# Grouped-query attention interleaved with the next chunk's projections, and transposes written as products with the identity

### What is the reference?

```python
xq = (x @ wq + bq).reshape(B, S, 32, 32)
xk = (x @ wk + bk).reshape(B, S, 8, 32)
xv = (x @ wv + bv).reshape(B, S, 8, 32)
q, k = _rope(xq, cos, sin), repeat(_rope(xk, cos, sin), 4)
v = repeat(xv, 4)
scores = einsum('bqhd,bkhd->bhqk', q, k) / sqrt(32)
out = einsum('bhqk,bkhd->bqhd', softmax(scores), v).reshape(B, S, 1024)
...
h = h + _L0_attn_ref(_layernorm(h), ...)   # 32 heads, causal, with rope and an output projection
...
h = h + _L1_attn_ref(_layernorm(h), ...)   # 4 heads, sigmoid scores, no softmax
...
h = h + _L3_attn_ref(_layernorm(h, axis=-1), L3_attn_wq, ...)
h = h + _L3_ffn_ref(_layernorm(h, axis=-1), ...)
```

### Which lines change?

First, each `pe.transpose` in the kernel becomes `turn`, an ordinary float32 product with the identity. Second, the grouped-query layer no longer finishes the projections of a chunk before its attention: the projections of the first chunk run alone, then the attention of chunk c is issued with the pieces of the projections of chunk c + 1 between its steps, by a fixed list `sched`, on every engine; the attention of the last chunk runs alone. Projections then use one bank (7) and rope, mean, variance and V transposes one (0); attention's transposes use one (5) instead of two, the product with V one (6). Rope is now two multiplications on GpSimd (cosine, sine) and two float32 products that sum in PSUM, where it was one multiplication on GpSimd, one product and two more steps on VectorE. Its high part is written by ScalarE, its low part by VectorE. The arrays of q, k, V and x are kept twice.

```diff
+        def turn(pe, out, x, unit):
+            return pe.matmul(out, x, unit, start=True, stop=True)
...
-                    mm = pe.transpose(PS[0:S, 5 + u % 2, j * S:(j + 1) * S], s_buf[g % SB][:, j, u, :],
+                    mm = turn(pe, PS[0:S, 5 + u % 2, j * S:(j + 1) * S], s_buf[g % SB][:, j, u, :],
                                       const("ident", S)[:, 0:S])
...
+        g_ps, r_ps = PS[:, 7, 0:CT], PS[:, 0, 0:CT]
+        pt_ps, o_ps = PS[0:S, 5, 0:QT * S], PS[:, 6, 0:QT * S]
+        fill = []
+        for m in range(NQ7):
+            fill += [("gemm", m, i) for i in range(4)]
+            if 1 <= m <= NR7:
+                fill.append(("rope", m - 1, 0))
+            if m == 3:
+                fill.append(("mean", 0, 0))
+            if m == 7:
+                fill.append(("var", 0, 0))
+        fill += [("turn", 0, 0), ("turn", 1, 0)]
+        cost = dict(gemm=0.68, rope=0.9, mean=0.45, var=0.45, turn=0.85)
...
+        def project_p(pe, d, p, what, m, i):
+            if what == "gemm":
...
+                        pe.wait_ge(QA.sem, QA.at(f"ev{m - 1}", d))
+                for k in (2 * i, 2 * i + 1):
+                    for w_part, x_part in ((0, 0), (0, 1), (1, 0)):
+                        mm = pe.matmul(g_ps, w[:, k, w_part, f * P:f * P + P], xs[p][:, x_part, k, :],
...
+            elif what == "rope":
+                r_free(pe, what, m, d)
+                pe.wait_ge(QG.sem, QG.at(f"sin{m}", d))
+                pe.matmul(r_ps, ident, tcos[m % 2], start=True, stop=False)
+                pe.matmul(r_ps, const("rotate"), tsin[m % 2], start=False, stop=True).then_inc(QP.done(f"rope{m}"), 1)
...
             def _(pe):
-                with pe.Fori(0, NC) as c:
-                    for m in range(NQ7 + 2):
...
-                    for g in range(GROUPS + LAG):
...
+                for what, m, i in fill:
+                    project_p(pe, 0, 0, what, m, i)
+                def attend(c, slot, more):
+                    for i in range(GROUPS + TAIL):
+                        g = i - TAIL
+                        for k in range(6):
+                            if k == 0 and i < GROUPS:
...
+                            if g >= 0 and 1 <= k <= 4:
...
+                            if g >= 0 and k >= 2:
...
+                            if more:
+                                for what, m, part in sched[6 * i + k]:
+                                    project_p(pe, c + 1, 1 - slot, what, m, part)
+                with pe.Fori(0, NC - 2, 2) as even:
+                    for slot in range(2):
+                        attend(even + slot, slot, True)
+                attend(NC - 2, 0, True)
+                attend(NC - 1, 1, False)
```

More of the change, by code:

```diff
@@ L970, in _ @@
                             for k in range(KT):
-                                mm = pe.transpose(PS[0:S, 5 + k // 4, k % 4 * P:k % 4 * P + P],
+                                mm = turn(pe, PS[0:S, 5 + k // 4, k % 4 * P:k % 4 * P + P],
                                                   vT[:, k, b * S:(b + 1) * S], ident)
@@ L1255, in _ @@
                     for f in range(2):
-                        mm = pe.transpose(PS[:, 1, f * HDH:(f + 1) * HDH], rows[x][:, f * P:(f + 1) * P],
+                        mm = turn(pe, PS[:, 1, f * HDH:(f + 1) * HDH], rows[x][:, f * P:(f + 1) * P],
                                           const("ident", HDH)[:, 0:HDH])
@@ L1824, in build @@
         units = list(enumerate(units))
+        NQ7, NR7, TAIL = 12, 10, 2
+        o = W_AT + KT * D + 2 * KT * 256
+        q0_at, k0_at, vT7, raw_at = o, o + CW, words(o + CW + 2 * CT, 2, CT), o + CW + 4 * CT
+        assert raw_at + 2 * CT <= STAGE_AT
+        q1_at, k1_at = STAGE_AT, STAGE_AT + CW
+        s3_at = k1_at + 2 * CT
+        assert s3_at + 3 * GH * S <= STAGE_AT + SLOTS * STAGE_W
+        o = STAGE_AT + SLOTS * STAGE_W
+        v7 = [words(o + i * CB * 256, CB, 256, rows=S) for i in range(2)]
@@ new lines, in build @@
+        o += 2 * CB * 256
+        tcos = [words(o + i * CT, CT) for i in range(2)]
+        tsin = [words(o + (2 + i) * CT, CT) for i in range(2)]
+        o += 4 * CT
+        pt7 = [words(o + i * QT * S, QT * S, rows=S) for i in range(2)]
+        o += 2 * QT * S
+        mx7 = [words(o + 16 * i, GH, rows=S) for i in range(3)]
+        sum7 = [words(o + 48 + 16 * i, GH, rows=S) for i in range(3)]
+        assert o + 96 <= XS1_AT
+        raw = [words(raw_at + i * CT, CT) for i in range(2)]
+        qs7 = [parts(at, KT, CT) for at in (q0_at, q1_at)]
@@ new lines, in build @@
+        ks7 = [parts(at, 2, CT) for at in (k0_at, k1_at)]
+        s7 = [words(s3_at + i * GH * S, QT, QT, S, rows=S) for i in range(3)]
+        g_ps, r_ps = PS[:, 7, 0:CT], PS[:, 0, 0:CT]
[9 more added lines that the diff above has]
+                fill.append(("var", 0, 0))
@@ new lines, in build @@
+        fill += [("turn", 0, 0), ("turn", 1, 0)]
+        cost = dict(gemm=0.68, rope=0.9, mean=0.45, var=0.45, turn=0.85)
+        gaps = []
+        for i in range(GROUPS + TAIL):
+            tail = i >= TAIL
+            gaps += [0.75 if i < GROUPS else 0.0] + ([0.45, 0.75, 0.75, 0.75, 0.3] if tail else [0.0] * 5)
+        whole = sum(gaps) + sum(cost[x] for x, _, _ in fill)
+        sched, at, now = [], 0, 0.0
+        for j, piece in enumerate(gaps):
+            now += piece
+            here = []
+            while at < len(fill) and (now < whole * (j + 1) / len(gaps) or j == len(gaps) - 1):
+                here.append(fill[at])
+                now += cost[fill[at][0]]
+                at += 1
+            sched.append(here)
@@ new lines, in build @@
+        assert at == len(fill)
+        r_before, last = {}, ("turn", 1)
+        for what, m, _ in fill:
+            if what != "gemm":
+                r_before[what, m] = last
+                last = (what, m)
+        QP, QA = Steps(sem("projection_tensor_steps")), Steps(sem("projection_scalar_steps"))
+        QV, QG = Steps(sem("projection_vector_steps")), Steps(sem("projection_gpsimd_steps"))
+        QP.layer([f"{x}{m}" for x, m, i in fill if x in ("rope", "turn") or (x == "gemm" and i == 3)])
@@ L1825, in build @@
+        QA.layer([y for x, m, i in fill for y in
+                  ([f"ev{m}"] if (x, i) == ("gemm", 3) else [f"hi{m}"] if x == "rope" else
+                   [f"vt{m}"] if x == "turn" else [])])
+        QV.layer([f"lo{m}" for m in range(NR7)])
+        QG.layer([f"{x}{m}" for m in range(NR7) for x in ("cos", "sin")])
         ln_open(LN_BY_VECTOR)
@@ L1828, in build @@
         WV.layer([f"lo{u}" for u, _ in units], 1)
[L1829 to L1836, removed]
@@ L1837, in build @@
-        G.layer([f"rc{m}" for m in range(NR7)] + [f"norm{g}" for g in range(GROUPS)])
-        pe_names = []
-        for m in range(NQ7 + 2):
-            pe_names += ([f"qkv{m}"] if m < NQ7 else []) + ([f"rot{m - 2}"] if 2 <= m < NR7 + 2 else [])
-        pe_names.append("Vt0")
-        for g in range(GROUPS + LAG):
-            pe_names += ([f"S{g}"] if g < GROUPS else []) + (value_names(g - LAG) if g >= LAG else [])
-        PE.layer(pe_names)
+        V.layer([x for i in range(GROUPS + 3) for x in
+                 ([f"ctx{i - 3}"] if i >= 3 else []) + ([f"sum{i - 1}", f"rcp{i - 1}"] if 0 < i <= GROUPS else [])
+                 + ([f"max{i}", f"mask{i}"] if i < GROUPS else [])])
@@ new lines, in build @@
+        AC.layer([x for i in range(GROUPS + TAIL) for x in
+                  ([f"pt{i - TAIL}_0", f"pt{i - TAIL}_1"] if i >= TAIL else []) + ([f"exp{i}"] if i < GROUPS else [])
+                  + ([f"pt{i - TAIL}_2", f"pt{i - TAIL}_3"] if i >= TAIL else [])])
+        G.layer([f"norm{i}" for i in range(GROUPS)])
+        PE.layer([x for i in range(GROUPS + TAIL) for x in
+                  ([f"S{i}"] if i < GROUPS else [])
+                  + ([f"{x}{i - TAIL}_{u}" for x, u in (("P", 0), ("P", 1), ("O", 0), ("P", 2), ("O", 1), ("P", 3),
+                                                        ("O", 2), ("O", 3))] if i >= TAIL else [])])
@@ new lines, in round_before, with r_free @@
+        def round_before(e, steps, name, d):
+            if not (isinstance(d, int) and d == 0):
+                e.wait_ge(steps.sem, steps.prev(name, d))
+        def r_free(pe, what, m, d):
+            who, k = r_before[what, m]
+            if who == "rope":
+                pe.wait_ge(QV.sem, QV.at(f"lo{k}", d))
+            elif who == "mean":
+                pe.wait_ge(LV.sem, LV.at("center", d))
+            elif who == "var":
+                pe.wait_ge(LV.sem, LV.at("n1", d))
+            elif (what, m) == ("rope", 0):
+                round_before(pe, QA, f"vt{k}", d)
+            else:
+                pe.wait_ge(QA.sem, QA.at(f"vt{k}", d))
@@ new lines, in project_p @@
+        def project_p(pe, d, p, what, m, i):
+            if what == "gemm":
+                w, f = (w_q, m) if m < KT else (w_k, m - KT) if m < NR7 else (w_v7, m - NR7)
+                if i == 0:
+                    if m == 0:
```

(240 more changed lines are left out.)

6 lines of the change are left out of this document (3 added, 3 removed).

### Where does the old version spend its time?

One profiled execution on the slowest core, in us unless ns is written; L12 is line 12 of the kernel. 1 busy time (PEld: TensorE's weight loads), 2 busy tenths in 40 slices (PEclk: granted clock), 3 DMA queues, 4 the chain that ended last, 5 costly groups with the idle time before them and its releaser, 6 DMA issues. The chain is left out here.

```text
span 5188.1 us, 86777 instructions
## 1 busy us (share of the span) xinstructions
PE 4036.1 (78%) x34338; PEld 3182.7 (61%) x34338; DVE 3360.4 (65%) x3435; ACT 1437.2 (28%) x2628; POOL 1246.1 (24%) x670
## 2 busy tenths in 40 slices
PE   0379888998888978865766676668978888887888
PEld 0267666776666768754444454445767777775666
DVE  8764546545455654466999999995666556664444
ACT  1432223212221113212444444441022222222000
POOL 2321323213230000001555565550012111220000
PEclk9788777887778988777999999989976677667999
DMA  0410000000020000000000000001010000002000
GB/s 24 156 57 26 26 18 10 26 26 26 18 99 17 0 0 0 9 0 37 34 34 33 34 33 34 33 7 64 0 49 2 2 1 2 2 2 78 18 18 26
DMA packets 18205, 140.07 MB, mean 27 GB/s; under 512 B 3772, under 2 KB 4424, under 8 KB 6504
## 3 DMA queue, kind: packets, MB, share of 16 engines
q1 hardware_dynamic: 17896, 135.48, 6.7%
HBM read 109.65 MB, written 24.76 MB: 26 GB/s over the span
## 5 line engine op out<-in xcount | busy, mean ns | idle before, releaser
L325 PE MATMUL banks<-arena 128*128 128x260 bf16 x4864 | 1358.4, 279 | 185.7 <-DVE arena L379 99.5
L326 PE MATMUL banks<-arena 128*128 128x260 bf16 x4864 | 1348.9, 277 | 0.0
L327 PE MATMUL banks<-arena 128*128 128x260 bf16 x4864 | 1348.3, 277 | 0.0
L1559 POOL TENSOR_TENSOR arena<-arena 128x1040 f32<-128x1040 f32 x256 | 629.3, 2458 | 1317.5 <-POOLq L1487 889.6
L1657 PE MATMUL banks<-arena 128*128 128x260 f32 x2048 | 569.2, 427 | 221.4 <-DVE arena L1592 220.6
L325 PEld LDWEIGHTS banks<-arena 128*128 128x128 bf16 x4864 | 476.0, 98 | 292.1 <-issue 156.6
L1657 PEld LDWEIGHTS banks<-arena 128*128 128x128 f32 x2048 | 406.6, 207 | 381.3 <-DVE arena L1592 316.5
L1580 DVE TENSOR_TENSOR_SCAN arena<-banks,arena 128x1040 f32<-128x1040 f32 x256 | 591.7, 2311 | 8.3 <-issue 5.0
L326 PEld LDWEIGHTS banks<-arena 128*128 128x128 bf16 x4864 | 482.8, 99 | 123.8 <-issue 14.5
L1620 ACT ACTIVATE banks<-arena 128x256 f32<-128x256 f32 x1024 | 425.8, 463 | 375.3 <-DVE arena L1580 375.3
L327 PEld LDWEIGHTS banks<-arena 128*128 128x128 bf16 x4864 | 474.9, 98 | 83.1
(11 more groups left out here) (232 smaller groups left out, 5294.7 us busy)
## 6 DMA issues: line engine op xcount, KB each, us to landing
arena<-bc_scratch SPq DMA_DIRECT2D x8, 4160.0 KB, 13.7
arena<-h_scratch SPq DMA_DIRECT2D x16, 1040.0 KB, 4.9
arena<-in_qkv_w SPq DMA_DIRECT2D x12, 1024.0 KB, 4.9
h_scratch<-arena SPq DMA_DIRECT2D x1, 8320.0 KB, 22.4
out_h<-arena SPq DMA_DIRECT2D x8, 1040.0 KB, 3.9
arena<-in_base_w SPq DMA_DIRECT2D x8, 1024.0 KB, 8.0
h_scratch<-arena SPq DMA_DIRECT2D x7, 1040.0 KB, 4.6
arena<-h_scratch SPq DMA_DIRECT2D x1, 7280.0 KB, 21.3
```

Source lines behind the costliest of these rows:

```text
L325: pe.matmul(out, w_of(k, 0), x_of(k, 0), start=first and k == 0, stop=False)
L326: pe.matmul(out, w_of(k, 0), x_of(k, 1), start=False, stop=False)
L327: mm = pe.matmul(out, w_of(k, 1), x_of(k, 0), start=False, stop=last and k == kts - 1)
L1559: g.tensor_tensor(st[i % ST], ux[:, m, :].unsqueeze(1).broadcast_to([P, UN, CT]), words(BC_AT + slot * BC_W + q * UW, UN, CT), ALU.mult).t ...
```

### How fast was the old version?

| what | before |
|---|---|
| median of 3 runs (lowest to highest) | 5194.68 us (5191.52 to 5196.03) |
| the profiled execution: its own time, its span | 5190.13 us, 5188.1 us |
| mean granted clock of TensorE, share of full speed | 0.833 |
| PE busy | 4036.1 us (78%) |
| DVE busy | 3360.4 us (65%) |
| ACT busy | 1437.2 us (28%) |
| POOL busy | 1246.1 us (24%) |

### What happened to the run time?

Run time went up by 3.6%.

The changed kernel takes 5384.77 us (median of 4 runs, 5383.34 to 5387.55) against 5195.35 us before in the same runs: 1.0362 times, interval 1.0344 to 1.038. It is 189 us slower, where 195 us faster was forecast; the profiled execution has a span of 5385.8 us.

A forecast was written before the change was run, and what follows sets the result against it. TensorE, held at a low clock by transposes, was taken to bound the grouped-query layer. 5195 less 148 there and 45 in the first attention layer gave 5002; predicted 5000 us, 8 times in 10 between 4870 and 5150.

The forecast's parts named there:

- the 148 us forecast: Grouped-query layer: eight chunks fall from 874 us to 726 us by interleaving at the full clock, 148 saved.
- TensorE sets the time in the grouped-query layer.: Grouped-query layer: TensorE bounds its eight chunks, 874 us, 109 each; busy 56.6 of 66 us in one attention stretch.
- What sets attention apart is transposes: Attention stretches: granted clock 0.51 against the scan layer's 0.94 was put down to transposes, absent from the scan layer.
- The price of a turned transpose: Each transpose made a product: about 0.09 us more at equal clock; about 0.125 us at full clock against 0.16.
- 45 us saved in the first attention layer: First attention layer: higher clock meets doubled records, GpSimd and VectorE become the limit; 45 us saved, nothing elsewhere.
- 76 us for an interleaved chunk, 12 for waits.: Grouped-query loop at full clock: 32 bf16 products, 10 float32 products, 18 other attention, 16 turned transposes; plus 12 waits, 88.
- The two ends: Grouped-query layer: first projections alone and last attention alone, not interleaved, 55 us each.
- The way to slower that was named: Products of 65 columns or waits keep the clock low: 124 us a chunk, end at 5,370 us; slower had chance 0.09.

### Why was the prediction wrong?

The changed kernel is slower for two separate causes of about the same size, each shown by taking it away.

**First, writing the transposes as products costs 112 to 114 us.** With transpose instructions put back the changed kernel takes 5272.69 us for 5384.77; with the wait of the second cause also removed, 5165.63 for 5279.86. By the profiles of the first pair, 74 us of it are in the first attention layer, 37 in the grouped-query layer and 11 in the second attention layer. Rewriting alone, in the kernel before, costs 198 us (5397.04 for 5198.97).

**Second, one wait in the interleaved loop costs 105 to 107 us.** Once a chunk TensorE stood still for 6.3 us: it could turn no more probabilities before ScalarE had copied the last ones out, and in ScalarE's queue that copy stood behind the square of the next chunk's layernorm, which waited for VectorE. With the square moved behind the copies the kernel takes 5279.86 us for 5384.77, or 5165.63 for 5272.69 with transposes.

With both taken away the rest of the change is 28 us faster than the kernel before (5165.63 for 5193.48): 113 + 106 - 28 is 191, near the 189 us measured. That rest is the interleaving together with the new rope and the new use of the banks, which were not taken apart. So it does gain, but far less than the 148 us forecast: by the profiles the grouped-query layer then takes 862 us where it took 896.

- *"TensorE sets the time in the grouped-query layer."* Right as far as it goes: TensorE is busy 87% of the interleaved loop. But one step of ScalarE, moved, took 14 us off each chunk.
- *"What sets attention apart is transposes", and so the full clock comes with the products.* This step failed, and the direction with it. With products in place of all transposes and no interleaving, TensorE was 93% busy in an attention stretch of 77 us and was granted 0.50; in the changed kernel's last attention, which runs alone, it was granted 0.53 over 82 us. The comparison with the scan layer (0.94 at 65% busy) changed two things at once: that layer has no transposes, and most of its products are full ones of 128 x 128 with 260 columns, where attention's are 65 x 65, 65 x 32 or 32 x 65. The forecast said that its rows did not isolate the transposes and went on as if they did. The Trainium skill (TensorE: Matmul & The Clock Gate, Part 4: PE-mode transpose) says that the full clock does not engage for transpose mode. The runs agree only in that attention alone, with transposes, was granted 0.51 before; in the interleaved loop with transposes and the square moved the granted clock was 0.89, and transposes themselves ran at the full level, four in 0.33 us for 0.63 at the low one; the measurement decides. Which property of the small products leaves the clock low was not tried.
- *The price of a turned transpose.* It was taken from products of another shape (65 x 32, 0.25 us at the low clock, so 0.125 at the full). The 65 x 65 product took 0.27 and 0.155 us, the transpose 0.16 at the low clock: even with the full clock nothing was to be won against the transpose of before.
- *45 us saved in the first attention layer, where VectorE and GpSimd would become the limit, and nothing elsewhere.* The layer lost 75 us. The clock of its attention stretches hardly rose (0.50 to 0.57 in two stretches of 50 us), the dearer products filled the time, TensorE going from 80% to 91% busy there, and VectorE and GpSimd did not become the limit. The second attention layer, left out of the sum, lost 11.
- *"76 us for an interleaved chunk, 12 for waits."* The chunk took 121. By the starts of successive rows its work at the full clock is an estimated 88 us, 12 more than the sum had: 32 for the projections and 10 for rope and means, as forecast; 20 for the turned probabilities, not 16; and 26 for the rest of attention with the turns of V, not 18, for the sum halved its old busy time, but four products with V took 1.0 us at the low clock and 0.6 at the full. TensorE is idle 16 us a chunk, not 12. The 17 that remain are put down to the low clock (a granted 0.83 is 34% of the time at the low level), where the sum had full speed throughout. About half of them, and 5 us of the idle time, hang on the one wait: moving the square gave 14 us a chunk, twice the wait's own 6.3.
- *The two ends.* The last attention, alone, took 82 us instead of 55, at the low clock and with products. With transposes it took 70.
- *The way to slower that was named*, products that leave the clock low or waits between small steps that let it fall, with 124 us a chunk and 5,370 us at the end, came within 15 us. Both of its conditions were met, but that the sum came so near is partly luck: it took 76 us of work at a clock of 0.68, and the loop had 88 us at 0.83. It stood under the 0.09 for slower, because a contrast of two stretches was taken for a cause.

The feed-forward layer behind the grouped-query one also moved, and not by chance of one profile: it took 494 us in both kernels without interleaving, 505 and 502 in the two with interleaving and transposes, 483 and 479 in the two with interleaving and products. So some 22 us of what the products cost ahead of it came back there. Why is open.

### What carries over to other kernels?

A low clock in one stretch and a high one in another does not name the instruction to blame: the stretches must differ in that alone. A price must come from the very shape that will run. When work is interleaved, write down for each step of the path what stands ahead of it in every engine's queue; one off-path step that waits for a third engine blocks all that is behind it. Count such a wait for more than its length when TensorE's clock may fall after it.

### What did the runs show of the hardware?

An ordinary float32 product with the identity leaves two records and costs, at the low clock, 1.7 times (65 x 65, 1.07 us for four against 0.63) to 1.9 times (128 x 65, 3.61 us for eight against 1.90) a transpose instruction; at the full clock, in the interleaved loop, it is 1.9 times (65 x 65, 0.62 us against 0.33). TensorE can be 93% busy for 77 us and stay at 1.2 GHz, without any transpose: so it was in the attention of the kernel before with all its transposes rewritten. And with bf16 products of 128 x 128 mixed in between the same small products, the granted clock is at 0.92 of full over six periods of the loop, once the one long wait is out of it; with transposes in place of the turned products it is at 0.89.
